# Matrix operands placed at multiples of 2048 bytes in a graph convolution with a mixture of experts

## The chip, the cores and the metric

The kernel runs on one core of one Trainium2 chip. The metric is the device time of the kernel in microseconds, the median of several runs; the kernel before takes 1334.79 us (three runs, 1334.24 to 1335.13).

## What is computed

A graph convolution layer over 3327 nodes of 512 features, then a feed-forward layer with eight experts, of which each node uses two. Everything is float32.

```python
def gnn(x, adj, w):                       # x: (3327, 512), adj: (3327, 3327)
    A = adj + eye
    d = rsqrt(sum(A, axis=1))
    return elu(((A * d[:, None] * d[None, :]) @ x) @ w)

def ffn(x):                               # 8 experts, 512 -> 1024 -> 512
    gate = softmax(relu(x @ gw1 + gb1) @ gw2 + gb2)
    top_w, top_idx = top_k(gate, 2); top_w = softmax(top_w)
    return sum over e of combine[:, e] * (gelu(x @ we1[e] + be1[e]) @ we2[e] + be2[e])

x = x + gnn(layernorm(x), adj, w)
x = x + ffn(layernorm(x))
```

## The kernel before

Nodes are padded to 3328, that is 26 tiles of 128. A float32 operand is split into a rounded part `_hi`, which ACT writes, and a rest `_lo`, which DVE writes; the helper `three` (lines 1450 to 1454) then issues three matmuls, hi x hi, hi x lo and lo x hi, into the same PSUM bank. Each of them has its own weight load, which runs beside the matmul before it. In the profile a matmul's first named operand is the one that is streamed through the array, the second is the one that was loaded.

The work has three stages on TensorE, one after the other.

The first is the projection (`transpose_n`, `project`, lines 1456 to 1475) of the normalised nodes, interleaved with the first chunk of the adjacency product: per node tile four transposes, twelve projection matmuls and twelve adjacency matmuls, all of 512 columns but the transposes.

The second is the rest of the adjacency product (`unit`, line 1530): 156 further units of a node tile by a chunk of up to four column tiles, where 128x128 blocks of `a_hi` and `a_lo` are loaded and the 512 columns of `zs` are streamed. Between them stand the router's steps for pairs of tiles: transposes of `x_n` (line 1489), `gate` (line 1493: 24 matmuls of 256 columns, which load `gw1_hi` and `gw1_lo` and stream `xt_hi` and `xt_lo`), `logits` and `ranks`.

The third consists of 33 expert steps. A large step (26 of them) takes 256 gathered rows: `hidden` (line 1585) issues 8 x 4 x 3 = 96 matmuls of 256 columns, which load blocks of `w1_hi` and `w1_lo` and stream `xe_hi` and `xe_lo`; then come eight transposes of the next step's rows (line 1573) and `outward` (line 1618) with 48 matmuls of 512 columns, which load `h_hi` and `h_lo` and stream `w2_hi` and `w2_lo`. A small step (7 of them) takes 128 rows: `hidden_small` (line 1605) exchanges the roles and issues 24 matmuls of 512 columns, which load `xe` and stream `w1`. Steps 0 and 1 are mixed with the last router pair.

The order on each engine is written out by hand, with semaphores. SyncE's queue loads adjacency tiles, rows of the adjacency for the degrees, and the experts' weights; GpSimd's queue gathers and scatters rows.

All buffers in SBUF are placed by the function `at` (lines 105 to 113), which rounds a size up to 32 bytes and sets the next buffer behind the last, from byte 16,512 of a partition on (line 103). Buffers of the expert stage lie over those of the first two: from `common_end` on (line 246), from `nt_at` on (line 262) and from `phase1_end` on (line 265). The router's `gw1_*`, `xt_*` and `g_t` lie over the degree rows, from `rows_at` on (line 231). Two numbers, `w1_tile` and `w2_tile` (lines 456 and 457), say by which tile of `zs` the places of the first expert weights are free; they are worked out from differences of these offsets.

```python
zs = at("zs", [P, NT, 2, D], F32R)               # line 136, at common_end
a_hi = at("a_hi", [P, RING, CW], F32R)
nt_hi = at("nt_hi", [P, 2, DC, P], F32R)         # line 220, at nt_at
xt_hi = at("xt_hi", [P, DC, 2 * P], F32R)        # line 235, behind gw1_lo and gw1_hi
w1_hi = at("w1_hi", [P, DC, H], F32R)            # line 249, behind w1_raw at common_end
h_hi = at("h_hi", [P, HC, S_ROWS], F32R)         # line 257
xe_hi = at("xe_hi", [P, DC, S_ROWS], F32R)       # line 266, at phase1_end
```

Of the kernel before, what the change touches and what calls it, by code (L numbers as in the profile page):

```python
# [71 lines left out]
RING = 4  # L72
X_RING = 3


LISTS = 4
Step = namedtuple("Step", "n row side small nth set at")

# [21 lines left out]
def build(nc, x, adj, adj_t, w, gw1, gb1, gw2, gb2, we1, be1, we2, be2, out):  # L100
    ctx = ExitStack()
    with ctx:
        arena = [-(-nc.sbuf_base // 32) * 32]

        def at(name, shape, dt):

            n = 1
            for k in shape[1:]:
                n *= k
            size = -(-n * (2 if dt == BF16 else 4) // 32) * 32  # L110
            t = nc.alloc_sbuf_tensor_at(name, shape, dt, offset=arena[0])
            arena[0] += size
            return t

        def sem(name):
            return ctx.enter_context(nc.semaphore(name))

# [10 lines left out]
        tok_id = at("tok_id", [P, NT], I32)  # L128
        base0 = at("base0", [P, E], F32)
        base = at("base", [P, E], F32)  # L130
        common_end = arena[0]


# [75 lines left out]
        is_odd = at("is_odd", [P, N_SMALL], F32)  # L209

        HALF = NP // 2
        rows_at = arena[0]
        row_in = at("row_in", [P, 3, HALF], F32)

        def over(name, shape, dt, place):

            return nc.alloc_sbuf_tensor_at(name, shape, dt, offset=place)

        nt_at = arena[0]
        nt_hi = at("nt_hi", [P, 2, DC, P], F32R)  # L220
        nt_lo = at("nt_lo", [P, 2, DC, P], F32R)
# [32 lines left out]
        w2_lo = at("w2_lo", [P, HC, D], F32R)  # L254
        s_h = at("s_h", [P, H], F32)
        be2_sb = at("be2_sb", [P, 2, D], F32)
        h_hi = at("h_hi", [P, HC, S_ROWS], F32R)
        h_lo = at("h_lo", [P, HC, S_ROWS], F32R)
        y_sb = at("y_sb", [P, 2, SJ, D], F32)
# [23 lines left out]


        consts = sem("consts")
        const_ld = sem("const_ld")
        w_ld = [sem(f"w_ld{d}") for d in range(DC)]
        a_ld = [sem(f"a_ld{i}") for i in range(RING)]
        x_ld = [sem(f"x_ld{i}") for i in range(X_RING)]
# [200 lines left out]
        def _(sp):  # L490
# [5 lines left out]
            def load_rows(j):  # L496
                for h in range(2):
                    n = 2 * j + h
                    if n >= 3:
                        sp.wait_ge(deg_done, n - 2)  # L500
                    sp.dma_start(row_in[:, n % 3, :], adj[j * P:(j + 1) * P, h * HALF:(h + 1) * HALF])\
                      .then_inc(row_ld[n % 3], 16)
# [1211 lines left out]
```

## Time and profile before

| | us |
|---|---|
| median of three runs | 1334.79 |
| the profiled execution | 1336.93 |
| its span, first to last instruction | 1335.3 |
| TensorE busy in it | 1305.0 |
| VectorE (DVE) busy | 846.3 |
| ScalarE (ACT) busy | 731.6 |
| GpSimd (POOL) busy | 380.1 |

The profile is of one execution. Busy times are unions of the instructions' durations; matmuls overlap, and their ends are modelled, so the mean duration of one is longer than the interval at which they follow each other. That interval is read from the start times of the timeline. PEld is TensorE's weight load. The granted clock is the share of 2.4 GHz that TensorE was given; it is 0.997 over the span.

### The profile page before, as it was taken

Reading aid. Unit: us, or ns where it says so; the run is one execution under the profiler, and the core shown is the slowest. Engines: PE = TensorE matmul, PEld = TensorE weight load, DVE = VectorE, ACT = ScalarE, POOL = GpSimd, SP = SyncE. Lnnn points to the kernel's source line nnn. Section 1 sums busy time; section 2 is a strip of 40 time slices with the busy share of each in tenths; the row PEclk is TensorE's granted clock in tenths of the full one; section 3 lists DMA queues with packets and bytes.
Section 4 is the critical chain, followed back from the end, with each engine's and each line's share of the span. In section 5 each row is a group of like instructions: output and inputs, shape, how many; then the busy total and the mean of one; then the engine's idle time right before and its main releaser. Section 6 shows DMA issues by size and latency. Waiting matters only on the chain.

```text
span 1335.3 us, 21802 instructions
## 1 busy us (share of the span) xinstructions
PE 1305.0 (98%) x7401; PEld 1132.9 (85%) x7401; DVE 846.3 (63%) x1545; ACT 731.6 (55%) x1166; POOL 380.1 (28%) x462
## 2 busy tenths in 40 slices
PE   6999999999999999999999999999999999999996
PEld 5788878888888888878889998988989889898995
DVE  6555455554456544567676767768677686776863
ACT  6788842323223232244645656757677576765772
POOL 3333222221122211234323223313323233223221
PEclk9999999999999999999999999999999999999998
DMA  9999855544455544367619757385834877742231
GB/s 353 375 386 391 305 197 135 135 104 123 130 126 135 132 98 131 98 183 213 190 17 297 217 145 219 64 252 145 257 70 89 248 213 194 221 136 47 64 56 24
DMA packets 128036, 230.79 MB, mean 173 GB/s; under 512 B 21040, under 2 KB 59696, under 8 KB 127968
## 3 DMA queue, kind: packets, MB, share of 16 engines
q1 hardware_dynamic: 105888, 175.34, 42.3%
q0 software_dynamic: 22080, 54.58, 16.7%
q8 instruction: 38, 0.62, 0.2%
q14 instruction: 30, 0.25, 0.1%
HBM read 257.63 MB, written 30.96 MB: 216 GB/s over the span
## 4 chain that ended last, share of the span: by engine, by line
PE 81%; DVE 4%; ACT 1%; issue 1%; DMA 1%; POOL 0%; SPq 0%; DVEq 0%; ACTq 0%; POOLq 0%
PE bank L1452 26%; PE bank L1454 25%; PE bank L1453 25%; PE bank L1573 2%; PE bank L1489 1%; PE bank L1510 1%; DMA a_raw<-adj_t_in 1%; PE bank L1601 1%; DVE w_lo L1229 0%; DVE h_lo L1265 0%; DVE a_lo L1065 0%; ACT bank L956 0%; DVE hot L1132 0%; DVE stat L1090 0%; ACT w_hi L929 0%
## 5 line engine op out<-in xcount | busy, mean ns | idle before, releaser
L1452 PE MATMUL bank<-zs,a_hi 128*128 128x512 f32 x676 | 268.2, 397 | 1.9 <-DVE zs L1058 1.2
L1454 PE MATMUL bank<-zs,a_lo 128*128 128x512 f32 x676 | 264.2, 391 | 0.0
L1453 PE MATMUL bank<-zs,a_hi 128*128 128x512 f32 x676 | 263.2, 389 | 0.0
L1452 PE MATMUL bank<-xe_hi,w_hi 128*128 128x256 f32 x832 | 234.1, 281 | 1.1 <-DVE xe_lo L1242 0.7
L1454 PE MATMUL bank<-xe_hi,w_lo 128*128 128x256 f32 x832 | 233.6, 281 | 0.0
L1453 PE MATMUL bank<-xe_lo,w_hi 128*128 128x256 f32 x832 | 233.6, 281 | 0.0
L773 POOL DMA_INDIRECT out_rows<-y_sb,list_r x51 | 90.7, 1778 | 414.9 <-DVE y_sb L1260 389.6
L939 ACT ACTIVATE w_hi<-w_raw 128x1024 fp32r<-128x1024 f32 x124 | 129.5, 1062 | 127.2 <-PE bank L1454 124.1
L1235 DVE TENSOR_TENSOR w_lo<-w_raw,w_hi 128x1024 fp32r<-128x1024 f32 x124 | 150.4, 1221 | 71.3 <-ACT w_hi L939 70.9
L1065 DVE TENSOR_TENSOR a_lo<-a_raw,a_hi 128x512 fp32r<-128x512 f32 (+1 forms) x182 | 116.8, 648 | 123.2 <-ACT a_hi L904 122.4
L904 ACT ACTIVATE a_hi<-a_raw 128x512 fp32r<-128x512 f32 (+1 forms) x182 | 108.3, 597 | 154.7 <-PE bank L1454 137.3
L1452 PE MATMUL bank<-w_hi,h_hi 128*128 128x512 f32 x472 | 187.5, 397 | 1.3 <-DVE h_lo L1265 1.3
L1454 PE MATMUL bank<-w_hi,h_lo 128*128 128x512 f32 x472 | 184.1, 390 | 0.0
L1453 PE MATMUL bank<-w_lo,h_hi 128*128 128x512 f32 x472 | 183.9, 390 | 0.0
L1229 DVE TENSOR_TENSOR w_lo<-w_raw,w_hi 128x1024 fp32r<-128x1024 f32 x124 | 150.6, 1222 | 19.9 <-ACT w_hi L929 19.9
L1454 PEld LDWEIGHTS bank<-xe_hi,w_lo 128*128 128x128 f32 x832 | 159.6, 192 | 0.0
L1452 PEld LDWEIGHTS bank<-xe_hi,w_hi 128*128 128x128 f32 x832 | 156.2, 188 | 2.8 <-DVE xe_lo L1242 1.1
L1453 PEld LDWEIGHTS bank<-xe_lo,w_hi 128*128 128x128 f32 x832 | 156.2, 188 | 1.0
L1454 PEld LDWEIGHTS bank<-zs,a_lo 128*128 128x128 f32 x676 | 126.8, 188 | 27.6
L1452 PEld LDWEIGHTS bank<-zs,a_hi 128*128 128x128 f32 x676 | 127.0, 188 | 26.8 <-DVE zs L1058 1.7
L1453 PEld LDWEIGHTS bank<-zs,a_hi 128*128 128x128 f32 x676 | 127.1, 188 | 25.0
L671 POOL DMA_INDIRECT lists<-pay,slot x52 | 57.3, 1102 | 288.4 <-DVE base L1155 276.2
(218 smaller groups left out, 2122.9 us busy)
## 6 DMA issues: line engine op xcount, KB each, us to landing
w_raw<-we_in SPq DMA_DIRECT2D x248, 512.0 KB
row_in<-adj_in SPq DMA_DIRECT2D x52, 832.0 KB, 7.0
a_raw<-adj_t_in SPq DMA_DIRECT2D x156, 256.0 KB, 3.3
x_in<-x_in SPq DMA_DIRECT2D x52, 256.0 KB, 5.2
be_sb<-be_in POOLq DMA_DIRECT2D x31, 256.0 KB, 5.8
out_rows<-x_in POOLq DMA_DIRECT2D x26, 256.0 KB, 3.9
xln<-x_n POOLq DMA_DIRECT2D x26, 256.0 KB, 4.7
a_raw<-adj_t_in SPq DMA_DIRECT2D x26, 128.0 KB, 3.8
```

The source lines that it names most:

```text
L671: pool.indirect_dma_start(out=lists[:, :], out_offset=bass.IndirectOffsetOnAxis(ap=slot[:, p % 2, q, k:k + 1].bitcast(U32), axis=0), in_=p ...
L773: pool.indirect_dma_start(out=out[:, :], out_offset=bass.IndirectOffsetOnAxis(ap=tokens[:, jj, 0:1].bitcast(U32), axis=0), in_=y_sb[:, st. ...
L904: act.activation(a_hi[:, u % RING, 0:n], a_raw[:, u % RING, 0:n], ACT.Copy).then_inc(a_hi_done, 1)
L939: act.activation(w2_hi[:, 2 * m:2 * m + 2, :], w2_raw[:, 2 * m:2 * m + 2, :], ACT.Copy).then_inc(w2_hi_done, 1)
L1065: dve.tensor_tensor(a_lo[:, u % RING, 0:n], a_raw[:, u % RING, 0:n], a_hi[:, u % RING, 0:n].bitcast(F32), ALU.subtract).then_inc(a_lo_done, 1)
L1229: dve.tensor_tensor(w1_lo[:, :, m * 256:(m + 1) * 256], w1_raw[:, :, m * 256:(m + 1) * 256], w1_hi[:, :, m * 256:(m + 1) * 256].bitcast(F3 ...
L1235: dve.tensor_tensor(w2_lo[:, 2 * m:2 * m + 2, :], w2_raw[:, 2 * m:2 * m + 2, :], w2_hi[:, 2 * m:2 * m + 2, :].bitcast(F32), ALU.subtract). ...
L1452: pe.matmul(dst, a_h, b_h, start=start, stop=False)
L1453: pe.matmul(dst, a_h, b_l, start=False, stop=False)
L1454: return pe.matmul(dst, a_l, b_h, start=False, stop=stop)
L1489: last = pe.transpose(bank[router_bank(p)][:, d * P:(d + 1) * P], x_n[:, q, d * P:(d + 1) * P], ident[:, :])
L1573: last = pe.transpose(bank[at_bank + jj][:, d * P:(d + 1) * P], x_g[:, st.at % 2, jj, d * P:(d + 1) * P], ident[:, :])
```

## The change

The function `align` moves the next free byte up to a multiple of 2048 (with `rest` left at 0). It is called four times: ahead of `common_end`, ahead of `rows_at`, ahead of `nt_at` and ahead of `h_hi`. No other line differs.

```diff
+ROW = 2048
...
+        def align(rest=0):
+            arena[0] += (rest - arena[0]) % ROW
...
         base = at("base", [P, E], F32)
+        align()
         common_end = arena[0]
...
         HALF = NP // 2
+        align()
         rows_at = arena[0]
         row_in = at("row_in", [P, 3, HALF], F32)
...
+        align()
         nt_at = arena[0]
         nt_hi = at("nt_hi", [P, 2, DC, P], F32R)
...
         be2_sb = at("be2_sb", [P, 2, D], F32)
+        align()
         h_hi = at("h_hi", [P, HC, S_ROWS], F32R)
```

## Rows read from the trace of the kernel before

**Rows 1.** The page: busy time of TensorE and DVE, and the chain that ended last.

```profile
PE 1305.0 (98%) x7401; PEld 1132.9 (85%) x7401; DVE 846.3 (63%) x1545; ACT 731.6 (55%) x1166; POOL 380.1 (28%) x462
...
PE 81%; DVE 4%; ACT 1%; issue 1%; DMA 1%; POOL 0%; SPq 0%; DVEq 0%; ACTq 0%; POOLq 0%
PE bank L1452 26%; PE bank L1454 25%; PE bank L1453 25%; PE bank L1573 2%; PE bank L1489 1%; PE bank L1510 1%; DMA a_raw<-adj_t_in 1%; PE bank L1601 1%; DVE w_lo L1229 0%; DVE h_lo L1265 0%; DVE a_lo L1065 0%; ACT bank L956 0%; DVE hot L1132 0%; DVE stat L1090 0%; ACT w_hi L929 0%
```

**Rows 2.** TensorE's waits: us in total, times, longest.

```profile
PE bank L1461 <- DVE x_n L1046: 7.4, 2, 6.3
PE bank L1452 <- DVE w_lo L1206: 2.8, 1, 2.8
PE bank L1489 <- issue: 1.7, 1, 1.7
PE bank L1452 <- DVE h_lo L1265: 1.3, 1, 1.3
...
PE bank L1452 <- DVE a_lo L1065: 0.7, 1, 0.7
...
PE bank L1452 <- DVE w_lo L1229: 0.4, 1, 0.4
```

**Rows 3.** Busy time by stage: start, projection, adjacency product, steps 0 and 1, loop.

```profile
core 0: us, PE busy (x) PEld busy (x) DVE busy (x) ACT busy (x) POOL busy (x), PEclk, DMA share, GB/s
0.00:28.00 28.00, 17.45 (x68) 13.66 (x69) 16.91 (x37) 18.30 (x26) 9.77 (x37) 1.00 0.95 359
28.00:177.00 149.00, 147.31 (x683) 120.03 (x682) 79.33 (x144) 121.23 (x173) 52.60 (x120) 1.00 0.97 363
177.00:624.00 447.00, 444.00 (x2235) 372.46 (x2234) 243.35 (x701) 139.99 (x267) 113.59 (x147) 1.00 0.51 134
624.00:706.00 82.00, 78.75 (x530) 71.26 (x529) 62.63 (x156) 43.58 (x72) 27.65 (x27) 1.00 0.42 103
706.00:1335.00 629.00, 617.48 (x3893) 555.48 (x3891) 444.09 (x510) 408.50 (x629) 176.51 (x134) 0.99 0.57 157
```

**Rows 4.** Groups of instructions: busy us, mean ns of one, idle before.

```profile
L1453 PE MATMUL bank<-zs,a_hi 128*128 128x512 f32 x676 | 263.2, 389 | 0.0
L1453 PE MATMUL bank<-xe_lo,w_hi 128*128 128x256 f32 x832 | 233.6, 281 | 0.0
L1453 PE MATMUL bank<-w_lo,h_hi 128*128 128x512 f32 x472 | 183.9, 390 | 0.0
```

**Rows 5.** Timeline of TensorE, undisturbed adjacency product: start us, us, instruction.

```profile
330.22 0.39 PE L1452 MATMUL bank<-zs,a_hi 128*128 128x512 f32 x1
330.44 0.39 PE L1453 MATMUL bank<-zs,a_hi 128*128 128x512 f32 x1
330.67 0.39 PE L1454 MATMUL bank<-zs,a_lo 128*128 128x512 f32 x1
...
342.46 0.39 PE L1452 MATMUL bank<-zs,a_hi 128*128 128x512 f32 x1
```

**Rows 6.** Timeline of TensorE, hidden layer of a large step, up to the transposes.

```profile
832.21 0.28 PE L1452 MATMUL bank<-xe_hi,w_hi 128*128 128x256 f32 x1
832.32 0.28 PE L1453 MATMUL bank<-xe_lo,w_hi 128*128 128x256 f32 x1
832.44 0.28 PE L1454 MATMUL bank<-xe_hi,w_lo 128*128 128x256 f32 x1
832.56 0.28 PE L1452 MATMUL bank<-xe_hi,w_hi 128*128 128x256 f32 x1
832.67 0.28 PE L1453 MATMUL bank<-xe_lo,w_hi 128*128 128x256 f32 x1
...
843.51 1.03 PE L1573 MATMUL bank<-ident,x_g 128*128 128x128 f32 x8
```

**Rows 7.** Timeline of TensorE, the router's first layer for one pair.

```profile
353.62 0.28 PE L1452 MATMUL bank<-xt_hi,gw_hi 128*128 128x256 f32 x1
...
353.97 0.28 PE L1452 MATMUL bank<-xt_hi,gw_hi 128*128 128x256 f32 x1
354.09 0.28 PE L1453 MATMUL bank<-xt_lo,gw_hi 128*128 128x256 f32 x1
...
356.37 0.28 PE L1454 MATMUL bank<-xt_hi,gw_lo 128*128 128x256 f32 x1
```

**Rows 8.** Timeline of TensorE, hidden layer of step 1 behind the rank matmuls.

```profile
662.22 0.17 PE L1523 MATMUL bank<-mask,ones_bf 128*128 128x8 bf16 x1
...
662.67 0.28 PE L1452 MATMUL bank<-xe_hi,w_hi 128*128 128x256 f32 x1
...
666.30 0.28 PE L1454 MATMUL bank<-xe_hi,w_lo 128*128 128x256 f32 x1
```

**Rows 9.** Timeline of TensorE, hidden layer of a small step.

```profile
819.08 0.39 PE L1452 MATMUL bank<-w_hi,xe_hi 128*128 128x512 f32 x1
...
822.52 0.39 PE L1452 MATMUL bank<-w_hi,xe_hi 128*128 128x512 f32 x1
```

**Rows 10.** Timeline of TensorE, adjacency product behind four transposes.

```profile
344.50 0.60 PE L1489 MATMUL bank<-ident,x_n 128*128 128x128 f32 x4
344.86 0.47 PE L1452 MATMUL bank<-zs,a_hi 128*128 128x512 f32 x1
345.17 0.39 PE L1453 MATMUL bank<-zs,a_hi 128*128 128x512 f32 x1
345.39 0.39 PE L1454 MATMUL bank<-zs,a_lo 128*128 128x512 f32 x1
345.62 0.40 PE L1452 MATMUL bank<-zs,a_hi 128*128 128x512 f32 x1
```

## What the change does to the time: the prediction

> **What bounds the kernel now.** Read the page first: TensorE is busy in 98% of the span, no other engine in more than 63%, and the chain that ended last consists of TensorE for 81%, nearly all of it on the three lines of the helper `three` [rows 1]. The list of waits shows how little that engine waits: after 6.3 us for the first normalised rows, no wait is over 2.8 us, and all DVE waits of one kind sum to 7.4 us at most [rows 2]. The table by stage says the same of each stage: 447 us of adjacency product with 444.0 busy, 629 us of expert loop with 617.5 busy, at a granted clock of 0.99 to 1.00, so at the upper level, 2.4 GHz [rows 3]. The time of this kernel is thus the sum of the intervals from one matmul's start to the next one's. Whatever the change saves or costs per matmul goes into the total one to one; whatever it does to DVE, ACT or a DMA stays under cover.
>
> The mean duration of a matmul (281 or 390 ns [rows 4]) is no interval, since matmuls overlap. The interval is read from starts in the timeline, over a run with no other instruction in it:
> - adjacency product, 512 columns: 330.22 to 342.46 us, 54 matmuls, 226.7 ns [rows 5]
> - expert hidden layer, 256 columns: 832.21 to 843.51 us, 96 matmuls, 117.7 ns [rows 6]
> - router's first layer, 256 columns, the same three lines: 353.97 to 356.37 us, 20 matmuls, 120.0 ns; its first three take 0.35 us together [rows 7]
> - the hidden layer of step 1 after the rank matmuls: 662.67 to 666.30 us, 32 matmuls, 113.4 ns [rows 8]
> - hidden layer of a small step, 512 columns: 819.08 to 822.52 us, 15 matmuls, 229.3 ns [rows 9].
>
> The same instruction form with 256 columns has three levels: 113.4, 117.7 and 120.0 ns. Nothing waits in any of these runs. The router's level and the hidden layer's are each entered from a stream of 512-column matmuls, so the entry doesn't separate them. What does is the place of the operands.
>
> **The change part by part.** From the sizes in lines 119 to 270 and an arena that starts at byte 16,512, the old offsets modulo 2048 are: 352 for `zs`, `a_*`, `x_n`, and in the expert stage `w1_*`, `w2_*`, `s_h`, `h_*`; 800 for `gw1_*`, `xt_*`, `g_t`; 288 for `nt_*`, the projection's `w_*`, `x_g`, `xe_*`. Afterwards all are 0. (`ident` stays at 128, and the small bf16 operands of the rank step stay put.) No instruction, wait, queue or transfer is added or removed; `w1_tile` and `w2_tile` come from differences of offsets and keep their values, so the loads start at the same units.
>
> Each matmul runs beside the weight load of the next, so two addresses count: that of the streamed operand and that of the one being loaded. Their difference modulo 512 is 0 in the adjacency product (352 and 352), in the outward layer (352, 352), in the projection (288, 288) and in the router (800, 800). It is 64 bytes in just two places: the hidden layer (streams `xe` at 288, loads `w1` at 352) and the small steps' hidden layer (streams `w1`, loads `xe`). Those two are also the ones whose levels differ from their sisters: 117.7 against the router's 120.0 at 256 columns, 229.3 against the adjacency product's 226.7 at 512. I take it that with difference 0 a load and a stream meet each other always when both are 256 columns long in time (120.0), and run past each other where the stream is twice as long (226.7). The change brings the two odd places to difference 0 and leaves the difference everywhere else. Hence:
> 1. Hidden layer, 24 of its 26 large steps: 96 matmuls, now 11.30 us [rows 6]; at the router's level 3 x 117 + 93 x 120.0 ns = 11.51 us [rows 7]. 24 x 0.21 = +5.1 us. On the path: the same engine follows with the outward layer.
> 2. Steps 0 and 1. The 36 matmuls at 113.4 ns [rows 8] gain (120.0 - 113.4) x 36 = 0.24 us and 60 others 0.14 us; step 0 waits for split weights between its groups (the largest such waits are the 0.4 to 2.8 us of [rows 2]), so part of its growth is absorbed. Bounds 0 and +0.9 us, taken: +0.5.
> 3. Small steps: 7 x 24 matmuls, 229.3 to 226.7 ns [rows 9, 5]: at most -0.44 us; the last 6 of each 24 follow transposes and are in a transient, taken: -0.3.
> 4. Adjacency product, projection, outward layer (3,756 matmuls of 512 columns): both addresses move together, taken: 0. Bounds: below, they are at the smoothest level seen, so the run itself shows nothing to gain but the transient after transposes (the second starts 0.31 us after the first, then some at 0.23 [rows 10]), some 5 us in all if that went: over the whole product the intervals under 240 ns average 228.0 ns, 1.4 above the steady 226.7; above, the 229.3 of the small steps on all of them, +9.8 us.
> 5. Router: difference 0 before and after, 0 us. Transposes: four start within 0.36 us [rows 10] and read `ident`, which stays: 0.
> 6. DVE, ACT, DMA: same instructions, other addresses. The projection stage moves data at 97% of the DMA engines' time, yet TensorE idles 1.7 us in 149 there [rows 3]; with that cover gone a slower landing would show as waits for `a_lo`, now 0.7 us in all [rows 2]. Taken: 0.
>
> Does the place within a 2048-byte row matter by itself? The hidden layer's streams answer for crossings: `xe[:, d]` starts at 288 + 1024 d, so every second stream crosses a row's end and the others don't, and in [rows 6] the starts of both kinds stand 0.11 to 0.12 us apart. The same holds for the loads: one in four `w1` blocks crosses. So a crossing costs nothing visible.
>
> Sum: 5.1 + 0.5 - 0.3 = +5.3 us. The profiled execution has a span of 1335.3 us and took 1336.93 us, 1.6 us around the span, and 2.1 us above the median of 1334.79 us. The profile of the changed kernel should have a span of about 1340.6 us, and its median is forecast as 1334.8 + 5.3 = 1340.1 us, 0.4% slower. About 0.2% (2.7 us) is what a measurement of this kernel tells from no change.
>
> **A rule of the notes against this.** The trace shows 120.0 and 117.7 ns for one instruction form in [rows 6, 7]. The Trainium skill, "SBUF — State Buffer", section "Who interferes with whom", gives TensorE two independent read ports, one for the streamed operand and one for weight loads, which never wait on anyone; by that the two places could not differ through their addresses, and the change would be worth 0 us. The trace does not agree that all such streams run alike; that addresses are the cause it does not prove, so that outcome is rival B.
>
> **The rivals.**
> A (forecast). The hidden layer takes the router's level: +5.3 us, own range +3 to +7 us (1338 to 1342). Chance 0.48.
> B. Addresses play no part: the three levels are phases of the stream that its entry sets, as the rank matmuls set 113.4 in step 1 [rows 8]. All entries stay, so all levels do: 1334.8 us, chance 0.20. For it: 113.4 and 117.7 occur at the same addresses. Against it: 120.0 comes in the router's runs alone, though entered like the hidden layer.
> C. The hidden layer falls to 113.4 ns, because row starts bring load and stream apart: 24 x 96 x 4.3 ns = 9.9 us less, and 1.8 us more if the router's 312 matmuls follow (6.6 ns x about 280): 1323 to 1325 us, chance 0.15. For it: that level exists [rows 8]. Against it: the router has the difference that the hidden layer will have, and has never been there.
> D. Starts that lie 32 bytes off a multiple of 64 slow every stream. 512 columns at 2.4 GHz last 213.3 ns and take 226.7; 256 last 106.7 and take 113.4 at best: a sixteenth more in both, in proportion to length. Were this the offset's doing, 13.4 ns x 3,924 + 6.7 ns x 2,808 = 71 us would go: 1264 us, chance 0.08. Against it: a start costs once per stream, and what is seen grows with the stream. The Trainium skill's "TensorE: Matmul & The Clock Gate", section "Back-to-back issue gap", gives columns / 2.4 + 2.5 ns, that is 215.8 for 512; by that as much as 11 ns a matmul would be there to win, an estimate that no row here shows reached.
> E. The other side of A: with every buffer at the start of a row, the 512-column streams too meet their loads and go to the small steps' 229.3 ns: +9.8 us on top of A: 1350 us, chance 0.09. It decides if more than one in two of these matmuls takes over 228 ns.
>
> **How the numbers follow.** A and E are slower by over 0.2%: 0.57. B is same, 0.20. C and D are faster, 0.23. The range from 1323 to 1345 us holds A, B and C, with the bounds of parts 2 and 4 below E, and leaves out D and E, 0.17.
>
> **What would show it.** Right: 96 hidden matmuls of a large step in 11.5 us instead of 11.30, 120 ns apart; adjacency runs still at 226.7; small steps near 227; span near 1340.6. Wrong: the hidden layer still at 117.7 (B) or at 113 (C), the adjacency run below 220 (D) or above 228 (E), or new waits of TensorE.

## The result, and the profile after

The changed kernel takes 1339.98 us (median of seven runs, 1338.0 to 1341.4), the kernel before in the same rounds 1334.79 us; the ratio is 1.0035, with a 95% interval of 1.0024 to 1.0047. The forecast was 1340.1 us.

The page of the changed kernel shows every engine busy for the same share; lines stand seven further down (the helper `three` is now L1459 to L1461). TensorE leads the chain in both, with 90% after 81%; the runs don't say what makes up that difference. The granted clock is 0.998 over the span, after 0.997, so it is no cause. These lines answer to [rows 1, 4]: TensorE's busy time, the chain, and the groups with their mean durations.

```profile
PE 1309.6 (98%) x7401; PEld 1138.7 (85%) x7401; DVE 846.9 (63%) x1545; ACT 730.6 (55%) x1166; POOL 380.6 (28%) x462
...
PE 90%; DVE 4%; DMA 3%; ACT 1%; issue 1%; POOL 0%; SPq 0%; ACTq 0%; DVEq 0%; POOLq 0%
...
L1460 PE MATMUL bank<-zs,a_hi 128*128 128x512 f32 x676 | 263.4, 390 | 0.0
...
L1460 PE MATMUL bank<-xe_lo,w_hi 128*128 128x256 f32 x832 | 235.5, 283 | 0.0
...
L1460 PE MATMUL bank<-w_lo,h_hi 128*128 128x512 f32 x472 | 184.0, 390 | 0.0
```

DVE, ACT and POOL are busy as long as before, within a microsecond. The group of 832 hidden-layer matmuls went from a mean of 281 to 283 ns, its two sisters alike; the 512-column groups moved by 1 ns at most. The intervals say it plainly. First the timeline of a large step, in answer to [rows 6] (start, duration, instruction):

```profile
771.06 0.28 PE L1459 MATMUL bank<-xe_hi,w_hi 128*128 128x256 f32 x1
...
782.45 0.28 PE L1461 MATMUL bank<-xe_hi,w_lo 128*128 128x256 f32 x1
782.57 0.49 PE L1580 MATMUL bank<-ident,x_g 128*128 128x128 f32 x3
```

96 matmuls take 11.51 us, where they took 11.30 [rows 6]. From the first hidden matmul of step 2 to that of the last large step the loop lasts 608.9 us before and 613.3 us after:

```profile
679.34 0.28 PE L1452 MATMUL bank<-xe_hi,w_hi 128*128 128x256 f32 x1
...
1288.27 0.28 PE L1452 MATMUL bank<-xe_hi,w_hi 128*128 128x256 f32 x1
```

```profile
676.38 0.28 PE L1459 MATMUL bank<-xe_hi,w_hi 128*128 128x256 f32 x1
...
1289.67 0.28 PE L1459 MATMUL bank<-xe_hi,w_hi 128*128 128x256 f32 x1
```

So +4.4 us of the +5.2 lie here, in the loop of expert steps.

The undisturbed adjacency product, in answer to [rows 5], keeps its interval: 47 matmuls in 10.65 us, 226.6 ns each.

```profile
330.22 0.39 PE L1459 MATMUL bank<-zs,a_hi 128*128 128x512 f32 x1
...
340.87 0.39 PE L1461 MATMUL bank<-zs,a_lo 128*128 128x512 f32 x1
```

The small step, in answer to [rows 9]: fifteen matmuls in 3.40 us, 226.7 ns each instead of 229.3.

```profile
817.24 0.39 PE L1459 MATMUL bank<-w_hi,xe_hi 128*128 128x512 f32 x1
...
820.64 0.39 PE L1459 MATMUL bank<-w_hi,xe_hi 128*128 128x512 f32 x1
```

TensorE's waits, in answer to [rows 2], are the old ones, and none of those over 1 us is longer:

```profile
PE bank L1468 <- DVE x_n L1053: 7.3, 2, 6.1
PE bank L1459 <- DVE w_lo L1213: 2.4, 1, 2.4
...
PE bank L1459 <- DVE a_lo L1072: 0.6, 1, 0.6
```

One thing has to be known to read the two spans. The profiled executions differ by 1.4 us (1335.3 and 1336.7), the medians by 5.2. Most of the gap comes from the projection stage: from its first adjacency matmul to that of the second chunk it lasts 151.0 us in the profile of before and 148.0 in that of after, and 147.7 to 152.9 us over the eleven profiled kernels (the two runs with a map left aside). Two of them, the kernel before and the one called router_64 below, place everything in that stage alike and have 151.0 and 148.5. It is the stage whose transfers use 97% of the DMA engines' time [rows 3], and single node tiles there take 6.1 to 6.7 us instead of 5.9 to 6.0. A single span therefore can't carry a statement about 5 us; a steady loop can.

### The profile page after: what moved, and what is told of

It reads as the page before. It is cut to its first block, busy times and chain, and to the rows that moved or that the text cites. A ratio compares the mean times of both kernels' runs of the same rounds, so it can differ in the third digit from the quotient of the medians.

```text
span 1336.7 us, 21802 instructions
## 1 busy us (share of the span) xinstructions
PE 1309.6 (98%) x7401; PEld 1138.7 (85%) x7401; DVE 846.9 (63%) x1545; ACT 730.6 (55%) x1166; POOL 380.6 (28%) x462
## 4 chain that ended last, share of the span: by engine, by line
PE 90%; DVE 4%; DMA 3%; ACT 1%; issue 1%; POOL 0%; SPq 0%; ACTq 0%; DVEq 0%; POOLq 0%
PE bank L1459 29%; PE bank L1461 28%; PE bank L1460 28%; DMA row_in<-adj_in 3%; PE bank L1580 2%; PE bank L1496 1%; PE bank L1517 1%; PE bank L1468 1%; PE bank L1608 1%; DVE w_lo L1236 0%; ACT row_in L884 0%; DMA a_raw<-adj_t_in 0%; DVE h_lo L1272 0%; DMA x_in<-x_in 0%; DVE a_lo L1072 0%
## 5 line engine op out<-in xcount | busy, mean ns | idle before, releaser
L1459 PE MATMUL bank<-zs,a_hi 128*128 128x512 f32 x676 | 268.1, 397 | 0.6 <-DVE a_lo L1072 0.6
L1461 PE MATMUL bank<-zs,a_lo 128*128 128x512 f32 x676 | 263.8, 390 | 0.0
L1459 PE MATMUL bank<-xe_hi,w_hi 128*128 128x256 f32 x832 | 235.8, 283 | 0.8 <-DVE xe_lo L1249 0.7
L1461 PE MATMUL bank<-xe_hi,w_lo 128*128 128x256 f32 x832 | 235.5, 283 | 0.0
L1072 DVE TENSOR_TENSOR a_lo<-a_raw,a_hi 128x512 fp32r<-128x512 f32 (+1 forms) x182 | 116.8, 647 | 123.7 <-ACT a_hi L911 123.1
L1459 PE MATMUL bank<-w_hi,h_hi 128*128 128x512 f32 x472 | 187.6, 397 | 1.2 <-DVE h_lo L1272 1.1
L1461 PE MATMUL bank<-w_hi,h_lo 128*128 128x512 f32 x472 | 184.2, 390 | 0.0
L1459 PEld LDWEIGHTS bank<-xe_hi,w_hi 128*128 128x128 f32 x832 | 159.6, 192 | 2.4 <-DVE xe_lo L1249 1.1
L1460 PEld LDWEIGHTS bank<-xe_lo,w_hi 128*128 128x128 f32 x832 | 159.6, 192 | 1.0
L1461 PEld LDWEIGHTS bank<-xe_hi,w_lo 128*128 128x128 f32 x832 | 159.6, 192 | 0.0
L1461 PEld LDWEIGHTS bank<-zs,a_lo 128*128 128x128 f32 x676 | 126.9, 188 | 27.4
L1459 PEld LDWEIGHTS bank<-zs,a_hi 128*128 128x128 f32 x676 | 127.0, 188 | 25.3 <-DVE a_lo L1072 0.7
```

Source lines behind the costliest of these rows:

```text
L1072: dve.tensor_tensor(a_lo[:, u % RING, 0:n], a_raw[:, u % RING, 0:n], a_hi[:, u % RING, 0:n].bitcast(F32), ALU.subtract).then_inc(a_lo_done, 1)
L1459: pe.matmul(dst, a_h, b_h, start=start, stop=False)
L1460: pe.matmul(dst, a_h, b_l, start=False, stop=False)
L1461: return pe.matmul(dst, a_l, b_h, start=False, stop=stop)
```

## The experiments

The theory, R: a matmul streams one operand while the next one's weights are loaded, and the difference of the two addresses sets the interval from matmul to matmul; whether an operand stands at the start of a row of 2048 bytes doesn't matter. The first rival, S: standing at a row's start matters by itself. The second, B of the prediction: the levels are phases that the entry into a run sets.

**The difference without the alignment.** One line in the kernel before moves `nt`, the projection's `w`, `x_g` and `xe` from 288 to 352 modulo 2048, where `a`, `zs`, `w1`, `w2` and `h` stand; none of these begins at a multiple of 2048:

```diff
+        arena[0] += 64
         nt_at = arena[0]
```

> The kernel before, with 64 bytes inserted ahead of nt_at, so that nt, the projection's w, x_g and xe stand at 352 modulo 2048 like zs, a, w1, w2 and h. Nothing begins at a multiple of 2048. Theory R (the difference between the streamed and the loaded address counts, the place in a row doesn't): the hidden layer goes from 117.7 to 120.0 ns per matmul, the adjacency runs of the projection stage go from 231 to 227 ns, the time is that of the changed kernel, 1340 us, 1338 to 1342. Theory S (starts at row boundaries count): hidden layer stays at 117.7 ns, adjacency runs at 231 ns, 1334.8 us.

Measured: 1339.74 us, ratio 1.0033, interval 1.0020 to 1.0046. A large hidden layer:

```profile
777.92 0.28 PE L1453 MATMUL bank<-xe_hi,w_hi 128*128 128x256 f32 x1
...
789.43 0.38 PE L1574 MATMUL bank<-ident,x_g 128*128 128x128 f32 x2
```

11.51 us, 119.9 ns each: the changed kernel's figure, with no buffer aligned. In the projection stage the adjacency runs went from 231 to 227 ns per matmul, as expected, and the usual period per node tile from 5.953 and 5.973 us in turn to 5.907 and 5.933; the changed kernel has 5.933 to 5.940.

**Only xe.**

```diff
-        arena[0] = phase1_end
+        arena[0] = phase1_end + 64
         xe_hi = at("xe_hi", [P, DC, S_ROWS], F32R)
```

> The kernel before, with xe alone moved by 64 bytes, from 288 to 352 modulo 2048, so that only the hidden layers (large and small) get difference 0; the projection keeps its 288. Theory R: hidden layer 120.0 ns, small steps 227 ns, adjacency runs of the projection stage still 231 ns; time 1340 to 1341 us. Theory S: all as before, 1334.8 us.

Measured: 1338.58 us, ratio 1.0028, interval 1.0016 to 1.0040; 96 hidden matmuls in 11.51 us, small steps at 226.7 ns, the projection's period at 5.953 and 5.973 us as before. The time lies just below the 1340 to 1341 us expected. Two buffers of 4 KB in each partition carry the slowdown (the bias table and the lists behind them move too, but no matmul reads those).

**Aligned, with xe off by 64.** The same line in the changed kernel.

> The changed kernel, with xe alone moved by 64 bytes, so that xe begins at 64 modulo 2048 and all else at 0. Theory R: hidden layer back at 117.7 ns, small steps at 229 ns, projection stage as in the changed kernel (227 ns); 1334 us, 1332.5 to 1335.5. Theory S (a start off the row boundary costs or saves by itself, and xe is now the one buffer off it): by S no value for 64 is known; if only a start at 0 counts, w1 is still there and the loads keep it, so the hidden layer would lie between 117.7 and 120.0 ns and the time between 1334 and 1340 us.

Measured: 1336.39 us, ratio 1.0006, interval 0.9996 to 1.0015: no difference from the kernel before, though 0.9 us above the range expected.

```profile
773.48 0.28 PE L1459 MATMUL bank<-xe_hi,w_hi 128*128 128x256 f32 x1
...
784.78 0.38 PE L1580 MATMUL bank<-ident,x_g 128*128 128x128 f32 x2
```

11.30 us, 117.7 ns each. So the slowdown is switched on without the alignment and off with it, by the difference alone, and S falls: starts at rows are not needed for the slowdown, and `w1` at one does not bring it alone. The small steps missed: 233.5 ns, not 229, which is 0.7 us over the seven of them. There the load now stands 64 bytes behind the stream, where it stood 64 bytes ahead; the sign counts at 512 columns.

**The router the other way.** In the kernel before, `xt` moved by 64 bytes (`arena[0] += 64` ahead of line 235). `g_t`, which the router's logits read, stands behind `xt` and moves with it, so "nothing else moves" in the expectation is not quite so.

> The kernel before, with the router's xt moved by 64 bytes, so that the router streams from 864 and loads from 800 modulo 2048; nothing else moves. Theory R: the router's first layer, 120.0 ns per matmul in both kernels so far, goes to the hidden layer's 117.7 to 117.8 ns; 24 matmuls in 2.83 us instead of 2.87; hidden layer and all else as before, time within 1 us of it. If the router's level is its own (its bank, its place in the order): 120.0 ns stays.

Measured: 1333.48 us (one run; before, on the same chip, 1334.89). The router's first layer for one pair:

```profile
350.62 0.28 PE L1453 MATMUL bank<-xt_hi,gw_hi 128*128 128x256 f32 x1
...
353.44 0.40 PE L1453 MATMUL bank<-zs,a_hi 128*128 128x512 f32 x1
```

24 matmuls in 2.82 us, 117.5 ns each; before, they took 2.87 us [rows 7]. The level belongs to the addresses and not to the router; this is the step on which the forecast's figure of 120.0 rested.

**A map of offsets.** Behind the last step of the changed kernel, matmuls that write to a PSUM bank nobody reads:

```diff
+            def stream(cols, s, r, n):
+                for i in range(n):
+                    pe.matmul(bank[0][:, 0:cols], w1_lo[:, 1 + i % 3, r:r + P], w1_hi[:, i % 4, s:s + cols],
+                              start=True, stop=True)
+            for s, r in PROBES:
+                stream(512, 0, 0, 12)
+                stream(256, s, r, 48)
+            for s, r in PROBES5:
+                stream(512, s, r, 36)
```

> The changed kernel with extra matmuls behind its last step, that write nothing that is used: for each pair (s, r) of offsets in words of 4 bytes a run of 12 matmuls of 512 columns at (0, 0) and 48 of 256 columns that stream w1_hi from word s on and load blocks of w1_lo from word r on; then runs of 36 matmuls of 512 columns. Theory R: 256 columns take 120.0 ns at s = r, also for s = r = 4, 8, 16, 88 words (16, 32, 64, 352 bytes); 117.7 ns at r - s = 16 words; other differences unknown, between 113.4 and 120.0 ns. 512 columns take 226.7 ns at s = r whatever s is, and about 229 ns at a difference of 16 words. Theory S: s = r = 8 words gives another interval than s = r = 0. Offsets cost by themselves (rival D of the prediction): 512 columns at s = 8 differ from s = 0 by more than 5 ns. The whole run is longer by the extra work, about 30 x (12 x 0.227 + 48 x 0.118) + 13 x 36 x 0.227 = 358 us.

> The changed kernel with extra matmuls behind its last step, as in the first map, with finer and with reversed differences, and seven runs of 256 columns that are entered through five of the small bf16 matmuls of the rank step instead of through 512 columns. Theory R with a period of 256 bytes: +264 and +520 bytes give 115.5 ns as +8 does; the pair (510, 512) in words does too. If the entry sets the level: behind the small matmuls some differences give 113.4 ns that gave 117.7 behind 512 columns (the difference of 64 bytes did so in the kernel before), while difference 0 stays at 120.0 ns. If the address alone sets it: the same levels as behind 512 columns.

A row of the timeline sums up a stretch: start, length, count. The interval is the length less one duration (0.28 us at 256 columns, 0.39 at 512), by the count less one. Here are 256 columns at differences of 0, 8, 64 and -32 bytes and with both at 352 bytes, then 512 columns at 0 and 32 bytes and with both at 352:

```profile
1331.82 5.20 PE L1691 MATMUL bank<-w_hi,w_lo 128*128 128x256 f32 x42
1348.74 4.90 PE L1691 MATMUL bank<-w_hi,w_lo 128*128 128x256 f32 x41
1382.24 5.11 PE L1691 MATMUL bank<-w_hi,w_lo 128*128 128x256 f32 x42
1526.28 5.06 PE L1691 MATMUL bank<-w_hi,w_lo 128*128 128x256 f32 x42
1518.62 4.36 PE L1691 MATMUL bank<-w_hi,w_lo 128*128 128x256 f32 x35
1567.19 6.28 PE L1691 MATMUL bank<-w_hi,w_lo 128*128 128x512 f32 x27
1582.16 7.63 PE L1691 MATMUL bank<-w_hi,w_lo 128*128 128x512 f32 x32
1667.74 4.92 PE L1691 MATMUL bank<-w_hi,w_lo 128*128 128x512 f32 x21
```

That is 120.0, 115.5, 117.8, 116.6 and 120.0 ns; and 226.5, 233.5 and 226.5 ns. From the starts of the runs' later halves, load minus stream, both in steps of 32 bytes:

| load behind stream, bytes | 256 columns, ns | 512 columns, ns |
|---|---|---|
| 0, 256, 512, 1024 | 120.0 | 226.7 (0, 256, 512) |
| 32 | 118.3 | 233.3 |
| 64 | 117.8 | 233.3 |
| 96 | 117.3 | 234.4 |
| 128 | 120.0 | 232.5 |
| 160 | 120.0 | not tried |
| 192 | 117.8 | 228.9 |
| -32 | 116.7 | 233.2 |
| -64 | 117.8 | 228.9 |

The map repeats after 256 bytes (+264 and +520 gave the 115.5 of +8). At a difference of 0 it makes no odds where both stand, as long as that is a multiple of 32 bytes: 32, 64, 128 and 352 bytes gave 120.0 ns, and 512 columns the same 226.7 with both at 32 bytes as with both at 0. That is what rival D of the prediction would have had different. Starts off a multiple of 32 don't follow the difference alone: both at 16 bytes gave 116.7 and 230.0 ns, and a difference of 8 gave 115.5 or 120.0 according to where the stream began (0 or 2040 bytes).

The runs entered through five small bf16 matmuls show the other half, at differences of 0 and 64 bytes:

```profile
1607.79 4.48 PE L1692 MATMUL bank<-w_hi,w_lo 128*128 128x256 f32 x36
1613.74 4.81 PE L1692 MATMUL bank<-w_hi,w_lo 128*128 128x256 f32 x41
```

120.0 and 113.3 ns. At 64 there are two levels, 117.8 and 113.3, and what ran before chooses. At 0 both entries gave 120.0, and at 8, 32, 96 and -32 bytes the entry through small matmuls gave the map's values again (115.5, 118.4, 117.4 and 116.7). Addresses and entry both matter, so B was half right: the phase exists, but of the differences tried with both entries only 64 has two levels.

**Two tries at the low levels.** Moving `xe` by 504 bytes would give a difference of 8, but a buffer has to begin at a multiple of 32, so that kernel has no time. Instead the first try shifts the halves of `w1` by 8 bytes (in the code `at("w1_hi", [P, DC * H + 8], F32R)[:, 2:2 + DC * H]`, and `w1_lo` alike), the other two put small matmuls ahead of each hidden layer and `xe` 448 bytes on:

```diff
+                    for i in range(1):                      # 3 in the other run
+                        pe.matmul(bank[1][:, 0:E], ones_bf[:, :], upper[:, 0:E], start=True, stop=True)
                     for k in range(HC):
                         hidden(st, k)
```

> The changed kernel with the halves of w1 beginning 8 bytes behind a multiple of 32 (xe stays at 0, so the loaded block stands 8 bytes behind the streamed one modulo 256), and w2, h, y and x_in 64 bytes further, with the outward layer's difference still 0. Theory R, map carried over: hidden layer 115.5 ns instead of 117.7 before and 120.0 in the changed kernel; small steps (stream at 8, load at 0 bytes) 233.3 ns; time against the kernel before 24 x 95 x 2.2 ns = 5.0 us less and 0.7 us more: 1329 to 1331 us. If the probe's pair of buffers was special: 117.7 to 120 ns and 1335 to 1340 us.

> The changed kernel with xe moved by 448 bytes (load stands 64 bytes behind the stream modulo 256, as in the kernel before) and one small bf16 matmul of 8 columns, whose result is not used, ahead of each large hidden layer from step 2 on. Theory R with a level that the entry sets: the hidden layer takes 113.4 ns per matmul, 95 x 4.3 ns = 0.41 us less per step, at a cost of 0.13 to 0.23 us for the small matmul and the broken lead of the weight load: 24 x 0.18 to 0.28 us less, time 1328 to 1331 us. If the address alone sets the level: 117.7 ns and 1337 to 1340 us.

> As the run with one small matmul ahead of the hidden layer, but with three. If one does not set the phase and several do: 113.4 ns here and 117.7 ns with one. If one is enough: as with one, and 2 x 25 ns x 24 = 1.2 us longer.

All three missed the low level. With `w1` shifted the kernel takes 1337.94 us (ratio 1.0023, 1.0012 to 1.0035) and a hidden layer 11.41 us, 118.8 ns. But the edit does not do what the expectation says of it: `w1_hi` is padded by 32 bytes, so `w1_lo` stands 40 bytes behind the stream and only `w1_hi` 8. Two loads in three have the difference 8 (115.5 ns on the map), one has 40 (119.1 ns); their mean would be 116.7. The map has no such mixture, so whether its 115.5 carries over to these buffers stays open. One small matmul gives 1339.07 us (1.0026, 1.0017 to 1.0034), three give 1341.23 us (1.0039, 1.0026 to 1.0052) and the same level. The hidden layer behind one:

```profile
770.36 0.18 PE L1644 MATMUL bank<-upper,ones_bf 128*128 128x8 bf16 x1
770.40 0.36 PE L1459 MATMUL bank<-xe_hi,w_hi 128*128 128x256 f32 x1
770.61 0.28 PE L1460 MATMUL bank<-xe_lo,w_hi 128*128 128x256 f32 x1
...
781.79 0.38 PE L1580 MATMUL bank<-ident,x_g 128*128 128x128 f32 x2
```

From the second start on, 95 matmuls in 11.18 us: 117.7 ns. From the small matmul to the transposes it is 11.43 us, 0.13 more than the 11.30 of [rows 6]. In the kernel before and in the map the small matmuls stood behind 256-column matmuls, here behind 512-column ones; whether that is what chooses the level was not tried and stays open.

**A difference of 32.** The changed kernel with `xe` at `phase1_end + 32`, then with `xt` moved by 32 as well.

> The changed kernel with xe alone moved by 32 bytes. The map has 116.7 ns for 256 columns at this difference (stream at 32, load at 0 bytes) and 233.3 ns for 512 columns (stream at 0, load at 32). Theory R, map carried over: hidden layer 116.7 ns, small steps 233.3 ns; against the kernel before 24 x 95 x 1.0 ns = 2.3 us less and 0.7 us more: 1333 to 1335 us. If the map only carries over at differences 0 and 64, as the run with w1 moved by 8 bytes suggests: between 116 and 120 ns, 1333 to 1341 us.

> The changed kernel with xe and the router's xt both moved by 32 bytes. Theory R: hidden layer 116.7 ns as with xe alone, router's first layer from 120.0 to 116.7 ns; 312 x 3.3 ns = 1.0 us less than with xe alone: 1331 to 1332.5 us, a ratio to the kernel before of 0.997 to 0.998. If the router's level doesn't follow the map at 32 bytes: 120.0 ns there, and the ratio of the run with xe alone, 0.998.

Measured: 1332.66 us with `xe` alone (ratio 0.9979, 0.9964 to 0.9993), just below the range expected, and 1331.69 us with both (0.9979, 0.9970 to 0.9989; `g_t` moves with `xt` again). A hidden layer of the first, then the router of the second:

```profile
771.01 0.28 PE L1459 MATMUL bank<-xe_hi,w_hi 128*128 128x256 f32 x1
...
782.22 0.38 PE L1580 MATMUL bank<-ident,x_g 128*128 128x128 f32 x2
```

```profile
351.24 0.28 PE L1460 MATMUL bank<-xt_hi,gw_hi 128*128 128x256 f32 x1
...
354.04 0.39 PE L1460 MATMUL bank<-zs,a_hi 128*128 128x512 f32 x1
```

11.21 us for 96, 116.8 ns, and 2.80 us for 24, 116.7 ns: the map's value in both places. The small steps went to 233 ns, as the map has it. Both kernels are faster than the one before, by 0.2%; the router's own microsecond lies within the intervals.

## Why the prediction was right, point by point

- Bound: right. The loop's growth arrived in the time, and no wait of TensorE over 1 us grew.
- Part 1, the hidden layer of 24 steps, +5.1 us: 11.30 to 11.51 us per step, 24 x 0.21 = 5.0. That the difference of the addresses sets the level, and the choice of the router as the measure, were borne out by rel_only, xe_only, aligned_xe64 and router_64.
- Part 2, steps 0 and 1, +0.5 us: from the first hidden matmul of step 0 to that of step 2 it is 52.9 us after 52.7, +0.2. In step 1 the level behind the rank matmuls went from 113.4 to 119 or 120 ns, as forecast. The hidden matmuls' intervals of the two steps, each counted up to 160 ns, grew by 0.8 us in all, and what is above that, the waits, shrank by 0.7. So 0.5 was too much, inside the bounds given.
- Part 3, small steps, -0.3 us: 229.3 to 226.7 ns over 15 of the 24, right.
- Part 4, 512-column streams, 0: steady intervals did not move, but transients did, in two places that cancel. Where the projection's buffers and the adjacency product's met (288 against 352), the usual period of a node tile fell from 5.963 to 5.936 us on average, 26 x 0.027 = 0.7 us. In the rest of the adjacency product the 1,716 intervals, each counted up to 260 ns, sum to 392.8 us after 392.1, +0.7. That lies in the first fifteen intervals behind the router's matmuls and transposes; 0.5 of it behind the logits, and the kernel router_64, where `g_t` had moved as well, has the same 0.5. The 0 was right as a sum, and by luck.
- Parts 5 and 6: the router stayed at 120.0 ns, DVE, ACT and the waits as they were.

The measured parts sum to 5.0 + 0.2 - 0.3 - 0.7 + 0.7 = +4.9 us, the medians to +5.2, with an interval of 0.0024 to 0.0047 of 1334.8, +3.2 to +6.3 us. The two agree within that; that 1340.1 came within 0.2 us of 1339.98 is closer than the working deserves. The span was forecast at 1340.6 and came at 1336.7, since the projection stage of a single profile moves by 5 us on its own.

The reading behind part 1 was too coarse in one point: the difference was taken modulo 512, and it counts modulo 256, with several levels between 0 and 256 and a sign at 512 columns. Among the map's multiples of 32, a difference of 0 is the worst at 256 columns, equal to 128 and 160, and the best at 512. That load and stream meet, or run past each other, is the prediction's picture of why; no run tests it. What the runs bear out is that the difference sets the interval. The rule of the Trainium skill's "SBUF — State Buffer", section "Who interferes with whom", by which the two read ports of TensorE wait on no one, does not fit: moving `xe` by 32 or 64 bytes changed 96 matmuls from 11.51 to 11.21 or 11.30 us, with every other matmul operand in place. C and E fell with the result's own profile: the hidden layer went to 120 ns and not to 113, and the adjacency product stayed at 226.6.

## What to carry to other kernels

Where float32 matmuls follow each other with a weight load each, take the interval from starts over an undisturbed run, and compare it between places of one instruction form: a difference there with no wait in it came from the operands' placement or from what ran just before. For streams of 256 columns keep the load's address off the stream's by 32 or 64 bytes modulo 256, and check the sign; for 512 columns keep them equal. Aligning everything to rows puts all pairs at a difference of 0, which is right for the streams of 512 columns and wrong for those of 256. This is shown for float32 operands with 128x128 loads on one core.

## What the runs showed of the hardware

One instruction form, with all operands at multiples of 32 bytes and no wait, takes between 113.3 and 120.0 ns at 256 columns, by placement and entry, and 226.7 to 234.4 ns at 512. The lowest levels are in proportion, 113.3 for 256 columns and 226.7 for 512, a sixteenth above the number of columns divided by 2.4 GHz (106.7 and 213.3), and no placement tried went below either. Two states at one placement persist for whole runs: the difference of 64 bytes kept 113.3 ns over 41 matmuls and 117.7 over 96. How loads and streams meet inside the engine, no run here shows.
